# The mean of a layer norm subtracted by TensorE and copied and squared by ScalarE, and nine small loads issued by SyncE

## The chip, the cores and the metric

The kernel runs on one core of a Trainium2 chip. The time is the device time of one execution in microseconds (us), the median of several runs. A core has five engines that run side by side, each with its own instructions in order: TensorE (PE in the rows; its weight loads are PEld), VectorE (DVE), ScalarE (ACT), GpSimd (POOL) and SyncE (SP), which only issues transfers. They wait for each other at semaphores. TensorE writes to PSUM only, and GpSimd works in SBUF only.

## The reference

The input `x` is (8, 256, 32, 32): 8 images of 1024 positions with 256 channels. Twelve layers of the same kind follow each other, each with its own weights:

```python
skip = x
mu = x.mean(-1, keepdims=True)
var = ((x - mu) ** 2).mean(-1, keepdims=True)
xn = (x - mu) / jnp.sqrt(var + LN_EPS) * ln_g + ln_b
xp = jnp.einsum('bld,ed->ble', xn, pw) + pb
z = jax.nn.silu(xp)
xf = jax.nn.softplus(jnp.einsum('bld,ed->ble', xp, cfw) + cfb)
x1 = _ssm(xf, dbcw, dtpw, dtpb, alog, dp)
...                      # x2: the same on the reversed sequence, with cbw, cbb
return x1 * z + x2 * z + skip
```

`_ssm` computes `delta`, `B` and `C` from its input by two small products, and then for each of 16 states the recurrence `h = exp(delta * A) * h + delta * B * x` over the 1024 positions; the sum of `h * C` over the states, plus `x * Dp`, is its result. The mean `mu` and the variance run over the 256 channels of a position.

## The kernel before

Channels lie on the 128 partitions, in two blocks (`c` = 0, 1), and positions along the free dimension, in two halves of 512 (`h`). One image in one layer is an iteration `it`; there are 12 x 8 = 96. An iteration has 64 tiles `k` of 128x1024, one for each block, direction and state. A tile passes through the engines like this:

- ScalarE, `tile_exp` (L562): `exp(delta * A)` into one of 11 buffers `tile`, or, for the 14 tiles of an image in `SHARED` (7, 11, 15, ...), into the PSUM buffer `bv`.
- TensorE, `rep_b` (L746): the row of `B` spread over all partitions into `bv[k % 2]`. It may begin once the scan two tiles earlier is done.
- VectorE, `times_b` (L918): `bv` times `u`; for the tiles in `SHARED` GpSimd does it instead, from SBUF (L406). Then VectorE's `scan` (L934), the recurrence. VectorE takes tiles in pairs: both multiplications, then both scans.
- GpSimd, `product` (L394): the result times the row of `C`, which SyncE loads into one of four buffers `c` (`load_c`, L317).
- TensorE, `add_up` (L756): adds the tile into `y` by eight transposes, `LAG` = 5 tiles later.

The steps that make an image ready (layer norm, projections, `delta`, `u`) belong to `prepare(k, n, s)`. Every engine calls it between the tiles of the image before, and a list of constants says at which tile `k` a step stands on each engine; negative numbers lie in the image still earlier, so -3 is tile 61 of image n-2. ScalarE takes a step `AHEAD` = 3 tiles later in its own order, as it is three tiles ahead. The start of the layer norm is, in this order: 

- TensorE at `MEAN_AT` = -3, both halves: `bank[h]` gets the mean (L789, `mean_w` holds 1/256), when the image is loaded in `pre`.
- VectorE at `CENTRE_AT` = -2 and 0: `w = pre - bank[h]` (L949).
- ScalarE at `SQUARE_AT` = -1 and 1: `pre = w * w` (L582).
- TensorE at `VAR_AT` = 1 and 3: the mean of the squares (L789); then ScalarE's `rstd` (L667, L669) and GpSimd's multiplication (L414).

`bank[0]` and `bank[1]` are two halves of one PSUM tensor, `banks`, which all these steps share.

`run_layers` drives each engine: a loop over the layers, in it a loop over pairs of images, then the last pair with the weights of the next layer. ScalarE also issues the loads of weights. `load_raw(layer)` stands at the head of the loop over the layers: 13 small DMAs for the next layer (four parts of `dbc_w` into `raw_dbc`, `dtp_w`, `A_log` and seven vectors of 1 KB). `load_square` loads the three square weights into `raw_w`, a view of `yt`, in the last pair of a layer; its first call stands at `RAW_AT` = -6 ahead of tile 54.

Of the kernel before, what the change touches and what calls it, by code (L numbers as in the profile page):

```python
# [10 lines left out]
P = 128  # L11
HALF = 512
# [5 lines left out]
def conv_seq_kernel(nc, x, ln_g, ln_b, proj_w, proj_b, convf_w, convf_b, convb_w, convb_b,  # L18
# [38 lines left out]
    MEAN_AT, CENTRE_AT, SQUARE_AT = (-3, -3), (-2, 0), (-1, 1)  # L57
# [18 lines left out]
             41: (1, 0, 0), 49: (1, 0, 1), 55: (1, 1, 0), 57: (1, 1, 1)}  # L76
    AHEAD = 3
# [7 lines left out]
    with ExitStack() as ctx:  # L85
# [50 lines left out]
        raw_dbc = sb("raw_dbc", [P, D])  # L136
# [12 lines left out]
        minus = sb("minus", [P, P], BF16)  # L149
        eps = sb("eps", [P, 1])  # L150
# [20 lines left out]
        mean_ready = sem("mean_ready")  # L171
# [94 lines left out]
        def run_layers(weights, slots, prepare, begin, tail, load_raw, e, first=FIRST, alone=0):  # L266
            def no_weights(part):
                pass

            def turn(it, b, s, more, next_weights=no_weights):  # L270

                slots(it, s, first, TILES, more, next_weights, b)
                if more:
                    slots(it + 1, 1 - s, 0, first, more - 1, no_weights, b)
                else:
                    tail(it, s, b)

            load_raw(0)

            for k in range(-EARLY, alone):  # L280
                prepare(k, 0, 0)
            for part in range(PARTS):
                weights(part, 0, 0)
            for k in range(alone, TILES):
                prepare(k, 0, 0)
            for k in range(-EARLY, FIRST - first):
                prepare(k, 1, 1)
            begin()
            slots(0, 0, 0, first, 2, no_weights)
            with e.Fori(0, LAYERS - 1) as layer:  # L290
                load_raw(layer + 1)
                with e.Fori(0, NB // 2 - 1) as pair:
                    it = layer * NB + pair * 2
                    turn(it, pair * 2, 0, 2)
                    turn(it + 1, pair * 2 + 1, 1, 2)
                it = layer * NB + (NB - 2)
                turn(it, NB - 2, 0, 2, lambda part: weights(part, layer + 1, it + 2))
                turn(it + 1, NB - 1, 1, 2)
            last = (LAYERS - 1) * NB
            with e.Fori(0, NB // 2 - 1) as pair:  # L300
                it = pair * 2 + last
                turn(it, pair * 2, 0, 2)
                turn(it + 1, pair * 2 + 1, 1, 2)
            turn(last + NB - 2, NB - 2, 0, 1)
            turn(last + NB - 1, NB - 1, 1, 0)

        def nothing(*_):
            pass


        @block.sync
        def _(sp):
# [18 lines left out]
            def step(it, b, src, ahead=True):  # L331
                s = b % 2
                sp.wait_ge(c_stored, it * 32 + 32)
                for k in range(TILES):
                    if k + B_AHEAD in SHARED:
                        load_b(it, k + B_AHEAD, s)
                    load_c(it, k, s)
                    if k == LOADX_AT and ahead:
# [16 lines left out]
            for b in range(NB):  # L355
                step(b, b, x_d)
            with sp.Fori(1, LAYERS - 1) as layer:
                for b in range(NB):
                    step(layer * NB + b, b, out_d)
# [8 lines left out]
        def _(pool):  # L368
# [6 lines left out]
            nc.gpsimd.memset(mean_w[:], 1.0 / D).then_inc(consts_ready, 1)  # L375
            nc.gpsimd.memset(eps[:], EPS).then_inc(consts_ready, 1)
            pool.wait_ge(consts_clear, 3)
# [4 lines left out]
            for part in range(3):  # L382
                pool.wait_ge(consts_clear, 3 + part)
# [3 lines left out]
            pool.wait_ge(consts_clear, 6)  # L387
# [98 lines left out]
        def _(act):  # L486
            nc.scalar.preload_act_table_set(TABLES)
            act.sem_inc(da_ready, SEED)
            act.wait_ge(consts_ready, 6)
# [5 lines left out]
            def load_raw(layer):  # L495

                act.wait_ge(turned_out, layer * 4)
                act.wait_ge(vec_copied, layer)
                act.wait_ge(a_exp, layer)
                one = slice(layer, layer + 1) if isinstance(layer, int) else bass.ds(layer, 1)  # L500
                if early(layer, 1):
                    load_square(0, one)
# [4 lines left out]
                act.dma_start(raw_dtp[:, :, P - RANK:P],  # L507
                              dtp_w[one].rearrange("o (c p) r -> p (o c) r", p=P)).then_inc(raw_loaded, 16)
                act.dma_start(raw_a[:], A_log[one].rearrange("o (c p) n -> p (o c) n", p=P)).then_inc(raw_loaded, 16)
                for i, vd in enumerate((ln_g, ln_b, proj_b, convf_b, convb_b, dtp_b, D_param)):  # L510
                    act.dma_start(raw_vec[:, i, :], vd[one].rearrange("o (c p) -> p (o c)", p=P),
                                  allow_slow_non_contiguous=True).then_inc(raw_loaded, 16)

            def weights(part, layer, n):
# [10 lines left out]
                if part == RAW_AT:  # L525
                    act.wait_ge(y_back, (n - 2) * DT + 1)
                    load_square(0, one)
                if part == 0:
# [171 lines left out]
        def _(pe):  # L700
            pe.sem_inc(summed, SEED)
            pe.wait_ge(consts_ready, 6)
# [149 lines left out]
            assert W_AT + PARTS - 1 < TILES + MEAN_AT[0]  # L852
# [57 lines left out]
        def _(dve):  # L910
# [32 lines left out]
            def prepare(k, n, s):  # L943
                for h in range(NH):
                    if k == CENTRE_AT[h]:
                        dve.wait_ge(mean_ready, n * 2 + (h + 1))
                        if not early(n, 2):
                            dve.wait_ge(skip_summed, (n - 1) * (DIRS * DT))
                        nc.vector.tensor_tensor(w[s][:, :, half(h)], pre[:, :, half(h)],  # L949
                                                bank[h][:].unsqueeze(1).to_broadcast([P, DT, HALF]),  # L950
                                                ALU.subtract).then_inc(centred, 1)

            def slots(it, s, k0, k1, more, weights, b=None):
                for k in range(k0, k1, 2):
# [9 lines left out]
                    if more:  # L964
                        for i in range(2):
                            prepare(k + i, it + 1, 1 - s)
                    if more > 1:
                        for i in range(2):
                            prepare(k + i - TILES, it + 2, s)
# [4 lines left out]
            run_layers(nothing, slots, prepare, nothing, tail, nothing, dve)  # L974
# [27 lines left out]
```

## Time and profile before

| | us |
|---|---|
| median of 3 runs | 19938.45 (19933.73 to 19941.18) |
| profiled execution | 19934.59 |
| its span, first to last instruction | 19932.9 |

| engine | busy, us | share of the span |
|---|---|---|
| VectorE | 19455.5 | 98% |
| GpSimd | 19157.3 | 96% |
| TensorE, matmuls | 14528.1 | 73% |
| ScalarE | 11945.0 | 60% |

A timeline row has the start in us from the span's start, the time in us, the engine and line, the operation, what it writes and reads, how many instructions are merged in the row, and in brackets the idle time of that engine just before, with what ended it. ACTq and SPq are the queues from which ScalarE and SyncE issue DMAs. An fp32 product of 128x512 makes two records (x2).

### The profile page before, as it was taken

How to read it: one execution, taken by the hardware profiler on the slowest of the kernel's cores; microseconds unless marked ns; L12 is line 12 of the kernel's file. 1: busy time of each engine (PE TensorE's matmuls, PEld its weight loads, DVE VectorE, ACT ScalarE, POOL GpSimd, SP SyncE). 2: the span in 40 equal slices, each digit the busy share in tenths (PEclk: the TensorE clock that was granted, in tenths of full speed). 3: DMA queues.
4: the chain of work that ended last, by engine and by line, in shares of the span. 5: the costliest groups of instructions: out<-in, count | busy, mean ns of one | idle time of the engine just before them, and what ended most of it. 6: DMA issues, size and time to landing. Idle time of an engine off the chain costs nothing.

```text
span 19932.9 us, 254164 instructions
## 1 busy us (share of the span) xinstructions
PE 14528.1 (73%) x76704; PEld 9891.2 (50%) x76704; DVE 19455.5 (98%) x11328; ACT 11945.0 (60%) x12793; POOL 19157.3 (96%) x8468
## 2 busy tenths in 40 slices
PE   7777777777777777777777777777777777777776
PEld 4454544445554454554545444445545454455454
DVE  7999999999999999999999999999999999999999
ACT  6565655656556565665656656565565656656564
POOL 7999999999999999999999999999999999999999
PEclk8999999999899899999999999999998999999998
DMA  6777777777777777777777777777777777777776
GB/s 213 229 235 228 232 233 228 234 229 236 227 230 236 225 235 233 226 235 230 236 228 234 233 225 236 228 233 232 228 236 224 235 234 228 234 229 235 230 235 215
DMA packets 1241817, 4594.63 MB, mean 231 GB/s; under 512 B 164480, under 2 KB 175232, under 8 KB 1191040
## 3 DMA queue, kind: packets, MB, share of 16 engines
q1 hardware_dynamic: 1106560, 4035.41, 59.3%
q0 software_dynamic: 82944, 503.35, 12.6%
q10 hardware_dynamic: 50688, 36.88, 0.7%
q8 instruction: 694, 11.37, 0.2%
q14 instruction: 931, 7.63, 0.1%
HBM read 4046.61 MB, written 134.22 MB: 210 GB/s over the span
## 4 chain that ended last, share of the span: by engine, by line
issue 46%; DVE 31%; PE 15%; ACT 5%; DVEq 1%; POOL 1%; ACTq 1%; DMA 0%; POOLq 0%
DVE tile L934 17%; DVE bv L918 11%; PE y L756 6%; PE bank L789 5%; PE bv L746 4%; ACT tile L562 2%; DVE w L949 1%; ACT pre L570 1%; ACT bv L562 1%; POOL tile L394 1%; ACT xf L567 1%; DVE z L941 1%; DVE yt L941 1%; PE bank L777 0%; DVEq L917 0%
## 5 line engine op out<-in xcount | busy, mean ns | idle before, releaser
L394 POOL TENSOR_TENSOR tile<-tile,c 128x1024 f32<-128x1024 f32 x6144 | 14669.4, 2486 | 670.1 <-DVE tile L934 572.4
L934 DVE TENSOR_TENSOR_SCAN tile<-tile,bv 128x1024 f32<-128x1024 f32 x4800 | 10775.0, 2275 | 138.7
L756 PEld LDWEIGHTS y<-ident,tile 128*128 128x128 f32 x49152 | 6530.2, 156 | 1125.5 <-issue 359.5
L756 PE MATMUL y<-ident,tile 128*128 128x128 f32 x49152 | 7068.6, 298 | 5.6 <-POOL tile L394 5.6
L746 PE MATMUL bv<-parts,select 128*128 128x512 bf16 x9600 | 3320.4, 432 | 5107.4 <-DVE tile L934 5092.9
L918 DVE TENSOR_TENSOR bv<-u,bv 128x1024 f32<-128x1024 f32 x4800 | 5720.0, 1214 | 118.9 <-PE bv L746 102.9
L562 ACT ACTIVATE tile<-delta,a_step 128x1024 f32<-128x1024 f32 x4800 | 5339.6, 1141 | 129.9 <-PE y L756 115.9
L746 PEld LDWEIGHTS bv<-parts,select 128*128 128x128 bf16 x9600 | 687.2, 104 | 7045.1 <-DVE tile L934 6808.2
L562 ACT ACTIVATE bv<-delta,a_step 128x1024 f32<-128x1024 f32 x1344 | 1504.4, 1119 | 3526.9 <-DVE tile L934 3354.2
L406 POOL TENSOR_TENSOR v<-u,v 128x1024 f32<-128x1024 f32 x1344 | 3347.3, 2491 | 0.0
L934 DVE TENSOR_TENSOR_SCAN tile<-bv,v 128x1024 f32<-128x1024 f32 x1344 | 3044.2, 2265 | 108.9 <-ACT bv L562 104.7
L789 PE MATMUL bank<-z,wt 128*128 128x512 f32 x3072 | 1399.2, 593 | 3.6 <-ACT xf L567 2.8
L589 ACT ACTIVATE z<-bank,pbias 128x512 f32<-128x512 f32 x384 | 263.6, 686 | 1086.1 <-PE bank L789 1086.1
L566 ACT ACTIVATE pre<-bank,vec 128x512 f32<-128x512 f32 x768 | 523.5, 682 | 583.5 <-PE bank L789 307.1
L789 PEld LDWEIGHTS bank<-z,wt 128*128 128x128 f32 x3072 | 546.9, 190 | 512.3 <-issue 505.1
L789 PE MATMUL bank<-pre,mean_w 128*128 128x512 f32 x1536 | 733.9, 611 | 8.2 <-DMA pre<-in_x_dram 6.1
L849 PE MATMUL bank<-dbc,wt_dbc 128*128 128x512 f32 x1536 | 728.8, 597 | 2.5 <-ACT parts L640 2.2
L566 ACT ACTIVATE tmp<-bank,vec 128x512 f32<-128x512 f32 x768 | 523.5, 682 | 333.7 <-PE bank L849 298.8
L789 PE MATMUL bank<-w,wt 128*128 128x512 f32 x1536 | 720.2, 602 | 1.3 <-ACT wt L546 1.3
L615 ACT COPY dbc<-bank 128x512 f32<-128x512 f32 x384 | 213.4, 581 | 749.9 <-PE bank L789 749.8
L582 ACT ACTIVATE pre<-w 128x1024 f32<-128x1024 f32 x192 | 203.3, 1059 | 690.5 <-DVE w L949 690.5
L567 ACT ACTIVATE delta<-bank,vec 128x512 f32<-128x512 f32 x768 | 527.9, 687 | 0.0
(74 smaller groups left out, 10264.3 us busy)
## 6 DMA issues: line engine op xcount, KB each, us to landing
c<-c_rows SPq DMA_DIRECT2D x6144, 512.0 KB, 4.7
v<-c_rows SPq DMA_DIRECT2D x1344, 512.0 KB, 5.9
w<-pre POOLq DMA_DIRECT2D x96, 1024.0 KB, 11.0
xf<-tmp POOLq DMA_DIRECT2D x96, 1024.0 KB, 11.8
delta<-pre POOLq DMA_DIRECT2D x96, 1024.0 KB, 10.7
delta<-tmp POOLq DMA_DIRECT2D x96, 1024.0 KB, 10.8
pre<-out_dram SPq DMA_DIRECT2D x88, 1024.0 KB, 6.8
out_dram<-z POOLq DMA_DIRECT2D x96, 512.0 KB, 9.1
```

The costliest lines, as they stand in the source:

```text
L394: nc.gpsimd.tensor_tensor(tile_of(k)[:], tile_of(k)[:], c_sb[k % NC][:], ALU.mult).then_inc(p_ready, 1)
L406: nc.gpsimd.tensor_tensor(v, u_of(d, s)[:, c, :], v, ALU.mult).then_inc(vp_ready, 1)
L562: nc.scalar.activation(to[:], delta_of(d, s)[:, c, :], ACT.Exp, scale=a_step[s][:, c, n:n + 1]).then_inc(da_ready, 1)
L566: nc.scalar.activation(scratch[j][:, e, half(h)], bank[i % 2][:], ACT.Abs, bias=bias).then_inc(abs_done, 1)
L567: nc.scalar.activation(to[:, e, half(h)], bank[i % 2][:], ACT.Relu, bias=bias).then_inc(done, 1)
L746: mm = pe.matmul(bv[k % 2][:, half(h)], select[:, n:n + 1].to_broadcast([P, P]), parts_of(d, s)[:, half(h)], start=True, stop=True)
L756: mm = pe.matmul(y[:, chunk(q)], tile_of(k)[:, chunk(q)], ident[:], is_transpose=True, start=(k % HALF_TILES == 0 and q % (CHUNKS // NH) = ...
L789: mm = pe.matmul(dst[:], lhs(c), rhs[:, c, half(h)], start=(c == 0), stop=(c == DT - 1))
L849: pe.matmul(bank[i % 2][:], wt_dbc[:, DT + e, :], dbc[:, half(h)], start=True, stop=True).then_inc(dtp_ready, 1)
L918: nc.vector.tensor_tensor(bv[k % 2][:], u_of(d, s)[:, c, :], bv[k % 2][:], ALU.mult).then_inc(v_ready, 1)
L934: nc.vector.tensor_tensor_scan(h, a, b, 0.0, ALU.mult, ALU.add).then_inc(h_ready, 1)
L941: nc.vector.tensor_tensor(to, banks[:], z[s][:, c, :], ALU.mult).then_inc(gated, 1)
```

## The change

The mean is no longer formed by itself. TensorE multiplies `pre` by a matrix that is the identity minus 1/256 on the diagonal block (`centre`) and minus 1/256 elsewhere (`minus_mean`), so that `bank[0]` and `bank[1]` hold both channel blocks of one half, already centred: four fp32 products for each half where two formed its mean. ScalarE copies `banks` to `w` and writes its square to `pre`, both out of PSUM. The two halves follow each other, as both need both banks: TensorE does the second at tile -1 and waits for the first half's square. VectorE's `prepare` is gone.

Of the small loads, those of `dtp_w`, `A_log` and the vectors are issued by SyncE, one behind each `load_c` of tiles 20 to 28 in the second image of a layer. The four parts of `dbc_w` follow ScalarE's first `load_square`; `raw_dbc` becomes a part of `yt`. For layer 0 ScalarE still issues them all.

```diff
-    MEAN_AT, CENTRE_AT, SQUARE_AT = (-3, -3), (-2, 0), (-1, 1)
+    CENTRE_AT, SQUARE_AT = (-3, -1), (-3, -1)
...
+    RAW_STEP, RAW_SLOT = 1, 20
...
-        raw_dbc = sb("raw_dbc", [P, D])
+        raw_dbc = yt[:, DT * D:DT * D + D]
...
+        minus_mean = sb("minus_mean", [P, 1])
+        centre = sb("centre", [P, P])
...
             with e.Fori(0, LAYERS - 1) as layer:
-                load_raw(layer + 1)
...
+        def load_part(e, i, one):
+
+            if i < N_VEC:
+                load = e.dma_start(raw_vec[:, i, :], vectors[i][one].rearrange("o (c p) -> p (o c)", p=P),
+                                   allow_slow_non_contiguous=True)
+            elif i == N_VEC:
+                load = e.dma_start(raw_dtp[:, :, P - RANK:P], dtp_w[one].rearrange("o (c p) r -> p (o c) r", p=P))
+            elif i == N_VEC + 1:
+                load = e.dma_start(raw_a[:], A_log[one].rearrange("o (c p) n -> p (o c) n", p=P))
+            load.then_inc(raw_loaded, 16)
...
+            def next_raw(layer, i):
+
+                if i == 0:
+                    sp.wait_ge(turned_out, layer * 4)
+                    sp.wait_ge(vec_copied, layer)
+                    sp.wait_ge(a_exp, layer)
+                load_part(sp, i, slice(layer, layer + 1) if isinstance(layer, int) else bass.ds(layer, 1))
...
                     load_c(it, k, s)
+                    if next_layer is not None and b == RAW_STEP and RAW_SLOT <= k < RAW_SLOT + RAW_PARTS:
+                        next_raw(next_layer, k - RAW_SLOT)
...
+            nc.gpsimd.memset(minus_mean[:], -1.0 / D).then_inc(consts_ready, 1)
+            nc.gpsimd.memset(centre[:], -1.0 / D).then_inc(consts_clear, 1)
...
+            nc.gpsimd.affine_select(out=centre[:], in_=centre[:], compare_op=ALU.not_equal, fill=1.0 - 1.0 / D,
+                                    base=0, pattern=[[-1, P]], channel_multiplier=1).then_inc(consts_ready, 1)
...
                 if part == RAW_AT:
                     act.wait_ge(y_back, (n - 2) * DT + 1)
                     load_square(0, one)
+                    load_dbc(one)
...
                     if k == SQUARE_AT[h]:
-                        act.wait_ge(centred, n * 2 + (h + 1))
-                        nc.scalar.activation(pre[:, :, half(h)], w[s][:, :, half(h)], ACT.Square).then_inc(squared, 1)
+                        act.wait_ge(centre_ready, n * 2 + (h + 1))
+                        if not early(n, 2):
+                            act.wait_ge(skip_summed, (n - 1) * (DIRS * DT))
+                        both = banks[:].rearrange("p (c t) -> p c t", c=DT)
+                        nc.scalar.copy(w[s][:, :, half(h)], both).then_inc(centred, 1)
+                        nc.scalar.activation(pre[:, :, half(h)], both, ACT.Square).then_inc(squared, 1)
...
-                    if k == MEAN_AT[h]:
+                    if k == CENTRE_AT[h]:
                         pe.wait_ge(x_loaded, (n + 1) * 16)
-                        pe.wait_ge(dtp_out, n * (2 * FILLS))
-                        if not early(n, 2):
-                            pe.wait_ge(gated, (n - 2) * DT + 1)
-                        over_channels(bank[h], lambda c: mean_w[:].to_broadcast([P, P]), pre, h).then_inc(mean_ready, 1)
+                        if h:
+                            pe.wait_ge(squared, n * 2 + h)
+                        else:
+                            pe.wait_ge(dtp_out, n * (2 * FILLS))
+                            if not early(n, 2):
+                                pe.wait_ge(gated, (n - 2) * DT + 1)
+                        for e in range(DT):
+                            for c in range(DT):
+                                mm = pe.matmul(bank[e][:], centre[:] if c == e else minus_mean[:].to_broadcast([P, P]),
+                                               pre[:, c, half(h)], start=(c == 0), stop=(c == DT - 1))
+                        mm.then_inc(centre_ready, 1)
                     if k == VAR_AT[h]:
-                        pe.wait_ge(squared, n * 2 + (h + 1))
-                        pe.wait_ge(centred, n * 2 + (h + 1))
+                        pe.wait_ge(squared, n * 2 + NH)
...
-            def prepare(k, n, s):
-                for h in range(NH):
-                    if k == CENTRE_AT[h]:
-                        dve.wait_ge(mean_ready, n * 2 + (h + 1))
-                        if not early(n, 2):
-                            dve.wait_ge(skip_summed, (n - 1) * (DIRS * DT))
-                        nc.vector.tensor_tensor(w[s][:, :, half(h)], pre[:, :, half(h)],
-                                                bank[h][:].unsqueeze(1).to_broadcast([P, DT, HALF]),
-                                                ALU.subtract).then_inc(centred, 1)
```

## Rows read from the trace of the kernel before

**Rows 1.** The page's part 1: busy us (share of the span) and instructions.

```profile
PE 14528.1 (73%) x76704; PEld 9891.2 (50%) x76704; DVE 19455.5 (98%) x11328; ACT 11945.0 (60%) x12793; POOL 19157.3 (96%) x8468
```

**Rows 2.** Waits, whole span: who waited for whom, us, times, longest.

```profile
DVE tile L934 <- ACT bv L562: 104.7, 24, 10.6
DVE bv L918 <- PE bv L746: 102.9, 308, 1.6
```

**Rows 3.** Groups by line and shape: count, busy us, mean ns, idle before and releasers.

```profile
L394 POOL TENSOR_TENSOR tile<-tile,c 128x1024 f32<-128x1024 f32 x6144 | 14669.4, 2486 | 670.1 <-DVE tile L934 572.4 <-DMA c<-c_rows 84.7
...
L949 DVE TENSOR_TENSOR w<-pre,bank 128x1024 f32<-128x1024 f32 x192 | 229.6, 1196 | 97.8 <-PE bank L789 97.8
...
L677 ACT COPY yt<-y 128x1024 f32<-128x1024 f32 x192 | 192.8, 1004 | 8.3 <-PE y L756 8.3
```

**Rows 4.** Timeline of ScalarE at the turn of a layer.

```profile
5108.90 0.69 ACT L589 ACTIVATE z<-bank,pbias 128x512 f32<-128x512 f32 x1 [1.03 <-PE bank L789]
5111.75 1.76 ACTq L505 DMA_DIRECT2D raw_dbc<-in_L_conv_dbc_w_dram  x3
...
5119.41 1.12 ACT L562 ACTIVATE bv<-delta,a_step 128x1024 f32<-128x1024 f32 x1 [9.83 <-issue]
```

**Rows 5.** Timeline of VectorE at the same turn.

```profile
5121.11 2.29 DVE L934 TENSOR_TENSOR_SCAN tile<-bv,v 128x1024 f32<-128x1024 f32 x1 [8.17 <-ACT bv L562]
```

**Rows 6.** Timeline of VectorE from the end of one image.

```profile
7338.50 1.20 DVE L949 TENSOR_TENSOR w<-pre,bank 128x1024 f32<-128x1024 f32 x1
7339.61 2.35 DVE L918 TENSOR_TENSOR bv<-u,bv 128x1024 f32<-128x1024 f32 x2
7341.88 4.46 DVE L934 TENSOR_TENSOR_SCAN tile<-tile,bv 128x1024 f32<-128x1024 f32 x2
7346.25 1.20 DVE L949 TENSOR_TENSOR w<-pre,bank 128x1024 f32<-128x1024 f32 x1
```

**Rows 7.** Timeline of TensorE in the same stretch.

```profile
7334.63 3.60 PE L789 MATMUL bank<-pre,mean_w 128*128 128x512 f32 x8
7338.06 0.59 PE L746 MATMUL bv<-parts,select 128*128 128x512 bf16 x2
...
7339.37 0.59 PE L746 MATMUL bv<-parts,select 128*128 128x512 bf16 x2
```

**Rows 8.** Timeline of TensorE, the mean group of two other images.

```profile
5056.05 4.46 PE L789 MATMUL bank<-pre,mean_w 128*128 128x512 f32 x8
...
6921.82 3.60 PE L789 MATMUL bank<-pre,mean_w 128*128 128x512 f32 x8
```

**Rows 9.** Timeline of VectorE in the second of these.

```profile
6927.37 1.20 DVE L949 TENSOR_TENSOR w<-pre,bank 128x1024 f32<-128x1024 f32 x1
```

**Rows 10.** Windows: length, engines' busy us, then granted clock, DMA share, GB/s.

```profile
7331.40:7334.60 3.20, 3.20 (x17) 3.20 (x16) 3.10 (x3) 1.68 (x2) 3.20 (x3) 0.52 1.03 225
7334.60:7338.10 3.50, 3.50 (x11) 1.50 (x10) 3.50 (x2) 2.59 (x3) 3.50 (x3) 1.00 0.95 291
```

**Rows 11.** Timeline of ScalarE in the stretch of Rows 6.

```profile
7339.73 1.06 ACT L582 ACTIVATE pre<-w 128x1024 f32<-128x1024 f32 x1 [2.54 <-DVE w L949]
...
7347.48 1.06 ACT L582 ACTIVATE pre<-w 128x1024 f32<-128x1024 f32 x1 [4.61 <-DVE w L949]
```

**Rows 12.** Timeline of ScalarE behind the first load of square weights.

```profile
4812.86 1.00 ACT L640 CAST parts<-bank 32x1024 bf16<-32x1024 f32 x1 [3.62 <-PE bank L782]
```

**Rows 13.** Timeline of ScalarE at an ordinary turn of the pair loop.

```profile
5532.31 1.12 ACT L562 ACTIVATE bv<-delta,a_step 128x1024 f32<-128x1024 f32 x1 [2.27 <-issue]
```

**Rows 14.** DMA issues: count, KB each, median us from issue to landing.

```profile
c<-c_rows SPq DMA_DIRECT2D x6144, 512.0 KB, 4.7
...
raw_vec<-in_L_conv_ln_g_dram ACTq DMA_DIRECT2D x12, 1.0 KB, 5.0
...
raw_vec<-in_L_conv_D_param_dram ACTq DMA_DIRECT2D x12, 1.0 KB, 3.3
```

**Rows 15.** Timeline of TensorE at the start of the run.

```profile
98.29 3.67 PE L789 MATMUL bank<-pre,mean_w 128*128 128x512 f32 x8 [1.45 <-ACT delta L567]
```

More of the change, by code:

```diff
@@ L170, in conv_seq_kernel @@
         stored = [sem(f"stored{c}") for c in range(DT)]
-        mean_ready = sem("mean_ready")
+        centre_ready = sem("centre_ready")
         centred = sem("centred")
@@ L276, in turn @@
                     tail(it, s, b)
-            load_raw(0)
+            load_raw()
             for k in range(-EARLY, alone):
@@ L308, in nothing @@
             pass
+        vectors = (ln_g, ln_b, proj_b, convf_b, convb_b, dtp_b, D_param)
+        RAW_PARTS = N_VEC + 2
+        def load_part(e, i, one):
[7 more added lines that the diff above has]
+            load.then_inc(raw_loaded, 16)
         @block.sync
@@ L329, in load_x, with step @@
                 sp.dma_start(pre[:], src[b]).then_inc(x_loaded, 16)
-            def step(it, b, src, ahead=True):
+            def next_raw(layer, i):
[4 more added lines that the diff above has]
+                load_part(sp, i, slice(layer, layer + 1) if isinstance(layer, int) else bass.ds(layer, 1))
+            def step(it, b, src, ahead=True, next_layer=None):
                 s = b % 2
@@ L355, in _ @@
             for b in range(NB):
-                step(b, b, x_d)
+                step(b, b, x_d, True, 1)
             with sp.Fori(1, LAYERS - 1) as layer:
                 for b in range(NB):
-                    step(layer * NB + b, b, out_d)
+                    step(layer * NB + b, b, out_d, True, layer + 1)
             last = (LAYERS - 1) * NB
@@ L382, in _ @@
             for part in range(3):
-                pool.wait_ge(consts_clear, 3 + part)
+                pool.wait_ge(consts_clear, 4 + part)
                 nc.gpsimd.affine_select(out=select[:], in_=select[:], compare_op=ALU.not_equal, fill=1.0,
@@ L386, in _ @@
                                         channel_multiplier=1).then_inc(consts_clear, 1)
-            pool.wait_ge(consts_clear, 6)
+            pool.wait_ge(consts_clear, 7)
             pool.sem_inc(consts_ready, 1)
@@ L488, in _ @@
             act.sem_inc(da_ready, SEED)
-            act.wait_ge(consts_ready, 6)
+            act.wait_ge(consts_ready, 8)
             def load_square(j, one):
@@ L493, in load_square, with load_dbc @@
                 act.dma_start(raw_w[:], wd[one].rearrange("o (c p) d -> p (o c) d", p=P)).then_inc(square_loaded, 16)
[L495 to L502, printed above, removed]
+            def load_dbc(one):
                 rows = dbc_w[one].rearrange("o e d -> (o e) d")
@@ L506, in load_raw @@
                 act.dma_start(raw_dbc[3 * BC:3 * BC + RANK, :], rows[0:RANK, :]).then_inc(raw_loaded, 16)
[L507 to L512, printed above, removed]
+            def load_raw():
+                load_square(0, slice(0, 1))
+                load_dbc(slice(0, 1))
+                for i in range(RAW_PARTS):
+                    load_part(act, i, slice(0, 1))
             def weights(part, layer, n):
@@ L701, in _ @@
             pe.sem_inc(summed, SEED)
-            pe.wait_ge(consts_ready, 6)
+            pe.wait_ge(consts_ready, 8)
             def weights(part, layer, n):
@@ L850, in prepare @@
                                       start=True, stop=True).then_inc(dtp_ready, 1)
-            assert W_AT + PARTS - 1 < TILES + MEAN_AT[0]
+            assert W_AT + PARTS - 1 < TILES + CENTRE_AT[0]
             due, at = [], -LAG
@@ L963, in slots @@
                             finish(it - 1, 1 - s, 1)
[L964 to L969, printed above, removed]
             def tail(it, s, b):
                 finish(it, s, 1)
-            run_layers(nothing, slots, prepare, nothing, tail, nothing, dve)
+            run_layers(nothing, slots, nothing, nothing, tail, nothing, dve)
 _INS = ['x'] + ['L0_conv_' + n for n in ('ln_g', 'ln_b', 'proj_w', 'proj_b', 'convf_w', 'convf_b', 'convb_w',
```

2 lines of the change are left out of this document (1 added, 1 removed).

## The prediction

> **What bounds the kernel now.** I read the busy times first [rows 1]: VectorE is busy for 19455.5 of 19932.9 us, GpSimd for 19157.3, the other two are well below. A share says only who is nearly full, so next come the waits. VectorE waits for hardly anybody: 104.7 us in all for ScalarE's exponentials, 102.9 us for TensorE's products in `bv` [rows 2]. GpSimd waits 572.4 us for VectorE's scans [rows 3]. So VectorE sets the pace, and GpSimd follows with some 5 us to spare in each of the 96 images. A VectorE instruction that goes is worth its whole time, unless another engine is late at that very place. Most of the 104.7 us lies at 11 places, one in each of the first 11 layers, where the loop over the layers turns: 5.06 to 10.55 us, 94.5 us together; one of them stands in [rows 4, 5].
>
> **What leaves VectorE.** L949 runs 192 times at 1196 ns [rows 3]. VectorE's instructions overlap a little, so its price is the distance to the next start, 7338.50 to 7339.61: 1.11 us [rows 6]. Two for each image, and 94 images lie in the steady part (two belong to the start): 94 x 2 x 1.11 = 209 us. GpSimd's 5 us an image are more than the 2.2 that VectorE would gain, so GpSimd doesn't become the bound; its lag grows by those 2 us.
>
> **What TensorE gets.** Today one group of eight records forms the mean of both halves: 3.60 us [rows 7]. Afterwards a group of that size centres one half, so the first group stands where the mean stood and costs nothing new; a second is added two tiles later. TensorE runs in order, and behind each group stand the products (L746) that VectorE needs for its next tile. Do they come in time once VectorE no longer spends 1.11 us on L949?
>
> First half, in the image of [rows 6, 7]: the last scan ends at 7338.50. The product for the next tile starts at 7338.06, right behind the mean group, and takes 0.59: ready at 7338.65, 0.15 us late. The one after starts at 7339.37, ready at 7339.96; VectorE, which begins its multiplication at 7338.65 and takes 1.13, wants it at 7339.78: 0.18 late. So L949 covers 0.33 us of lateness that will then be seen. 54 of the 94 images look like this. In 27 the group starts 5.55 us ahead of L949 rather than 3.87 [rows 8, 9], and nothing is late. In 13 it takes 4.46 us [rows 8], 0.86 longer, so 1.2 us is seen. Together 54 x 0.33 + 13 x 1.2 = 33 us. The group is slow where TensorE's clock is: in the 3.2 us ahead of this mean group the granted clock was 0.52, that is the lower of its two levels (1.2 GHz) for nearly all of it, after a wait for the scan; in the group it was 1.00 (2.4 GHz) [rows 10]. Bounds: nothing is late (0), or all of the first half's gain is lost (94 x 1.11 = 104 us). I take 33, by the rows of the kind itself.
>
> Second half: the new group waits until ScalarE has emptied both banks. ScalarE was idle for 2.54 us ahead of today's first square [rows 11], so it takes the first half as soon as it is there: centred at 7338.23, a copy of 1.00 (the nearest row is L677, also out of PSUM [rows 3]) and a square of 1.06 [rows 11], done at 7340.3. TensorE gets there at about 7340.7 and so doesn't wait. The group lasts until 7344.3, the product for the tile after next 0.59 more: 7344.9. VectorE wants it after a multiplication and two scans, at 7345.5 (7339.96 + 1.12 + the 4.37 between 7341.88 and 7346.25 [rows 6]). The cover is 0.6 us; once it is gone, each us of lateness costs 94 us. The second copy and square end at about 7346.4; today the second square starts only at 7347.48 [rows 11], so variance and normalisation don't come later.
>
> **What ScalarE gets.** One copy for each half, 192 x 1.00 us, on an engine that is busy for 60% [rows 1]. The wait moves: ScalarE now waits for TensorE ahead of the copy, with the exponentials of the next two tiles queued behind. The first of them, done by 7341.5, is wanted by the second scan at 7343.3. Priced at nothing; a square at 1.06 and a copy at 1.00 are the two ends for the copy, and either leaves that so. The Trainium skill, "ScalarE: Activation LUTs", section "Rules for kernel authors", speaks against this move: simple arithmetic belongs on VectorE, which it puts at up to about three times as fast per element in bf16. In fp32 and with a PSUM operand the rows here show 1.00 us on ScalarE against 1.20 on VectorE.
>
> **What moves to SyncE.** At the turn of a layer ScalarE issues 13 small loads: from 5111.75 it does that until its next exponential at 5119.41, which follows 9.83 us of "issue" [rows 4], and VectorE's scan stands 8.17 us for it [rows 5]. Four of the loads go to a place ahead of the layer's last turn, where ScalarE then idles 3.62 us for TensorE [rows 12]; issuing them takes some 2.3 us (three take 1.76 [rows 4]), so it is hidden. The other nine go to SyncE, spread over nine tiles of each layer's second image. What remains at the turn is the loop itself: at an ordinary turn the same exponential follows 2.27 us of "issue" [rows 13], and VectorE waits up to 1 us for it. So 94.5 - 11 x 0.8 = 86 us are won; bounds 75 and 95.
>
> On SyncE each of the nine stands between two loads of `c`, which land after 4.7 us; the small ones land after 3.3 to 5.0, the first of the vectors after 5.0 [rows 14]. With four buffers GpSimd wants a `c` three products after its issue, 3 x 2.39 us (14669.4 by 6144), and its waits for it are 84.7 us in the whole run [rows 3]. Priced at nothing. The other end: each load holds up the next `c` by its own landing, GpSimd loses 5.0 - 2.5 us nine times, 23 us a layer; TensorE adds a product up five tiles after its scan, some 16 us, so up to 14 us of such a lag would reach VectorE, 11 x 14 = 150 us. The Trainium skill, "DMA: Bandwidth & Descriptors", section "Issuing engines are not separate DMA queues", holds that issuing from another engine saves only the sequencer's time, usually small beside the transfer. By that rule this part would bring nearly nothing and the sum would be near 19772; the 9.83 us of "issue" speak against it.
>
> **The start.** For the first two images the second group can't begin before the first half is copied and squared: one more group, 3.67 us [rows 15], and 2.1 to 3.2 us of ScalarE each time, about 13 us in all; bounds 5 and 20.
>
> **The sum.** The profiled execution took 19934.6 us, its span 19932.9; the median of the runs is 19938.5, 0.02% more, so one sum serves for both. 19934.6 - 209 + 33 - 86 + 13 = 19686; I say 19690. By the bounds without SyncE's: 19934.6 - 209 - 95 + 5 = 19636 and 19934.6 - 209 + 104 - 75 + 20 = 19775.
>
> **Rivals.** *TensorE takes back the first half*: the lateness that L949 covers is 1.1 us in every image, because the group runs at the low clock more often once VectorE presses. For it: 0.52 in [rows 10]; against: the 27 images without any. 19934.6 - 209 + 104 - 86 + 13 = 19757, chance 12%.
>
> *The layer's turn stays*, since the wait there is the loop and not the issuing, or since the loads on SyncE cost as much through `c`. For it: the pause of 2.27 us at every turn; against: 13 issues in a row inside the wait. 19772, up to 19840 with SyncE's high end; chance 12%. The rule on issuing engines would end here.
>
> *Slow copies on ScalarE*: the second group is late from a copy of 1.6 us on, and each further us costs 94. For it: no row of a copy into `w`; against: every ScalarE row of this size lies near 1 us. At 2 us 19725, chance 2%. The rule on ScalarE, taken as 3 x 1.20 us, an estimate, would give some 19840.
>
> *Slower than before*: both groups run at the low clock, 7.0 us in place of 3.5. The product behind the first is then 3.6 us late; the second starts at 7343.7 and ends at 7350.7, its product 2.5 us late. 6.1 us lost against 2.2 gained: 94 x 3.9 = 367 us, and with the other terms 19934.6 + 367 - 86 + 13 = 20230. It turns slower than before from 3.0 us lost an image. For it: this stretch has the low clock in it; against: in 81 of 94 mean groups the clock was back, and the 13 lose only 0.86. Chance 5%.
>
> **How the numbers follow.** The forecast with its own spread, 19640 to 19750, has 66%; the first two rivals 24%, slow copies 2%, the slower case 5%; 3% are left for something that brings the time back to that of before. The range 19635 to 19795 holds the forecast and nearly all of the first two rivals. About 0.2%, 40 us, is what a measurement of this kernel can tell from no change: faster 92%, same 3%, slower 5%.
>
> **What will show it.** VectorE's busy time falls by about 215 us, to 19240, with no writes of `w` left. Its wait for ScalarE at L934 falls from 104.7 to about 20 us. Its wait for TensorE at L918 rises from 102.9 to about 140 us; over 200 would be the first rival or the low clock, which the granted clock in the centring groups tells apart. GpSimd's wait for VectorE falls to about 320 us, and its wait for `c` stays near 85; above 200 the loads on SyncE are in the wrong. ScalarE's copies into `w` take 1.0 us. The prediction is wrong if the time lies outside 19635 to 19795, and wrong in its reasons if these waits don't move as said.

## The result, and the profile after

The changed kernel takes 19806.61 us (median of 6 runs, 19788.35 to 19809.59), the kernel before 19939.98 us beside it (6 runs): a ratio of 0.993, 95% interval 0.9918 to 0.9943. That is 133 us gained where 250 were forecast, and outside the range of 19635 to 19795. The profiled execution took 19806.0 us, its span is 19804.3.

The page of the changed kernel, part 1 (busy us and instructions, as in [rows 1]) and the second line of part 4 (shares of the chain that ended last, by line):

```profile
PE 14712.6 (74%) x77472; PEld 9919.7 (50%) x77472; DVE 19253.0 (97%) x11136; ACT 12106.7 (61%) x12985; POOL 19166.2 (97%) x8471
...
DVE tile L968 16%; DVE bv L952 11%; PE y L784 6%; PE bv L774 4%; POOL tile L424 4%; PE bank L817 4%; DMA w<-pre 3%; DMA c<-c_rows 2%; PE bank L834 1%; POOL v L436 1%; ACT tile L586 1%; DVE z L975 1%; DVE yt L975 1%; ACT bv L586 0%; ACT pre L594 0%
```

VectorE's busy time fell by 202.5 us, close to the 215 foretold. But it was busy for 98% of the span and is now busy for 97%: part of what it no longer works it now waits. The chain says behind what: `DMA w<-pre` holds 3% of it, and GpSimd's products 4%.

Groups by line of the changed kernel (count | busy us, mean ns | idle before), which answer to L949 and L677 in [rows 3]:

```profile
L610 ACT ACTIVATE pre<-bank 128x1024 f32<-128x1024 f32 x192 | 197.0, 1026 | 0.0
L609 ACT COPY w<-bank 128x1024 f32<-128x1024 f32 x192 | 195.6, 1019 | 500.9 <-PE bank L834 500.9
```

The copy takes 1.019 us and the square 1.026, as supposed.

Waits of the changed kernel (us in all, times, longest), which answer to [rows 2] and to the idle time in [rows 3]; L952, L968 and L424 are the former L918, L934 and L394:

```profile
POOL tile L424 <- DVE tile L968: 408.0, 285, 2.2
...
DVE bv L952 <- PE bv L774: 322.8, 365, 118.5
...
PE bank L817 <- DMA w<-pre: 131.9, 81, 3.3
POOL tile L424 <- DMA c<-c_rows: 106.1, 132, 2.4
...
DVE tile L968 <- ACT bv L586: 43.3, 42, 2.7
```

The wait for the exponentials fell from 104.7 to 43.3 us. That for TensorE's products, without the 118.5 of the start, rose from 102.9 to 204.3. A third one was not in the prediction at all: TensorE waits 131.9 us, in 81 of the 96 images, for the transfer `w<-pre`. In the kernel before the same line reads:

```profile
PE bank L789 <- DMA w<-pre: 21.4, 28, 2.4
```

`w<-pre` is the accumulating DMA of 1 MB that finishes the softplus of one direction in `w` (`xs_of`). GpSimd issues it at `XS_AT[0]` = 24, behind product 24 in its own order. TensorE reads `w` in the group at `DBC_AT[0]` = 29, and behind that group stands the product for VectorE's tile 32. One image (number 38) in the kernel before, timeline of all engines, rows of VectorE, GpSimd and TensorE that make this chain:

```profile
7829.17 4.46 DVE L934 TENSOR_TENSOR_SCAN tile<-tile,bv 128x1024 f32<-128x1024 f32 x2
...
7835.24 1.09 POOL L418 DMA_DIRECT2D w<-pre  x1
...
7847.26 3.69 PE L789 MATMUL bank<-w,wt_dbc 128*128 128x512 f32 x8 [1.09 <-DMA w<-pre]
...
7850.79 0.59 PE L746 MATMUL bv<-parts,select 128*128 128x512 bf16 x2
...
7851.55 2.41 DVE L918 TENSOR_TENSOR bv<-u,bv 128x1024 f32<-128x1024 f32 x2
```

and the same image in the changed kernel:

```profile
7778.22 4.46 DVE L968 TENSOR_TENSOR_SCAN tile<-tile,bv 128x1024 f32<-128x1024 f32 x2
...
7786.26 1.20 POOL L448 DMA_DIRECT2D w<-pre  x1
...
7797.97 3.69 PE L817 MATMUL bank<-w,wt_dbc 128*128 128x512 f32 x8 [2.75 <-DMA w<-pre]
...
7801.50 0.59 PE L774 MATMUL bv<-parts,select 128*128 128x512 bf16 x2
...
7802.13 2.54 DVE L952 TENSOR_TENSOR bv<-u,bv 128x1024 f32<-128x1024 f32 x2 [1.45 <-PE bv L774]
```

Count from the start of scan 24, the first row. Before, GpSimd issues the transfer 6.07 us later, TensorE already waits 1.09 us for it, and the product is ready (7850.79 + 0.59 = 7851.38) 0.17 us ahead of VectorE's multiplication at 7851.55, which follows no wait. After, the transfer is issued 8.04 us behind that scan, 1.97 later. Of these, 1.66 us reach TensorE's group (19.75 us behind the scan, 18.09 before). The cover, the time by which the product was early, was 0.17 us; VectorE waits 1.45 us, nearly all of the rest.

Where the time went, by the tile at which VectorE waits (its idle time counted over its whole timeline, us):

| place | before | after |
|---|---|---|
| start | 97.8 | 118.5 |
| tile 0, for TensorE's product | 4.1 | 25.7 |
| tile 15, for the exponential: the layers' turns | 94.5 | 9.7 |
| tile 15, for the exponential: other turns | 10.2 | 28.5 |
| tile 32, for TensorE's product behind `w<-pre` | 0 | 77.2 |

The five rows make +53 and the busy time -202.5, together -149.5. The span fell by 128.6, so some 21 us of waiting were added elsewhere, in small pieces; the largest additions are 7 us each, at tiles 8 and 9 and at tile 46.

At the turn of a layer, timeline of ScalarE and VectorE in the changed kernel, the place of [rows 4, 5]:

```profile
5085.50 1.12 ACT L586 ACTIVATE bv<-delta,a_step 128x1024 f32<-128x1024 f32 x1 [4.27 <-DVE tile L968]
...
5086.83 2.29 DVE L968 TENSOR_TENSOR_SCAN tile<-bv,v 128x1024 f32<-128x1024 f32 x1 [1.50 <-ACT bv L586]
```

The scan stands 1.50 us where it stood 8.17.

### The profile page after: what moved, and what is told of

Read it like the earlier page. It is cut to its first block, busy times and chain, and to the rows that moved or that the text cites. A ratio compares the mean times of both kernels' runs of the same rounds, so it can differ in the third digit from the quotient of the medians.

```text
span 19804.3 us, 255322 instructions
## 1 busy us (share of the span) xinstructions
PE 14712.6 (74%) x77472; PEld 9919.7 (50%) x77472; DVE 19253.0 (97%) x11136; ACT 12106.7 (61%) x12985; POOL 19166.2 (97%) x8471
## 4 chain that ended last, share of the span: by engine, by line
issue 43%; DVE 28%; PE 15%; POOL 5%; DMA 5%; ACT 2%; DVEq 1%; POOLq 0%; ACTq 0%
DVE tile L968 16%; DVE bv L952 11%; PE y L784 6%; PE bv L774 4%; POOL tile L424 4%; PE bank L817 4%; DMA w<-pre 3%; DMA c<-c_rows 2%; PE bank L834 1%; POOL v L436 1%; ACT tile L586 1%; DVE z L975 1%; DVE yt L975 1%; ACT bv L586 0%; ACT pre L594 0%
## 5 line engine op out<-in xcount | busy, mean ns | idle before, releaser
L424 POOL TENSOR_TENSOR tile<-tile,c 128x1024 f32<-128x1024 f32 x6144 | 14711.6, 2499 | 524.5 <-DVE tile L968 408.0
L968 DVE TENSOR_TENSOR_SCAN tile<-tile,bv 128x1024 f32<-128x1024 f32 x4800 | 10775.1, 2275 | 142.8 <-ACT bv L586 5.1
L784 PEld LDWEIGHTS y<-ident,tile 128*128 128x128 f32 x49152 | 6407.7, 154 | 1092.1 <-issue 307.4
L784 PE MATMUL y<-ident,tile 128*128 128x128 f32 x49152 | 6939.8, 294 | 2.6 <-POOL tile L424 2.6
L774 PE MATMUL bv<-parts,select 128*128 128x512 bf16 x9600 | 3263.0, 425 | 4764.4 <-DVE tile L968 4748.5
L952 DVE TENSOR_TENSOR bv<-u,bv 128x1024 f32<-128x1024 f32 x4800 | 5724.6, 1213 | 351.0 <-PE bv L774 322.8
L968 DVE TENSOR_TENSOR_SCAN tile<-bv,v 128x1024 f32<-128x1024 f32 x1344 | 3044.2, 2265 | 43.5 <-ACT bv L586 38.2
L617 ACT ACTIVATE z<-bank,pbias 128x512 f32<-128x512 f32 x384 | 264.2, 688 | 1109.9 <-PE bank L817 1109.9
L609 ACT COPY w<-bank 128x1024 f32<-128x1024 f32 x192 | 195.6, 1019 | 500.9 <-PE bank L834 500.9
L817 PE MATMUL bank<-w,wt_dbc 128*128 128x512 f32 x768 | 390.4, 655 | 132.0 <-DMA w<-pre 131.9
## 6 DMA issues: line engine op xcount, KB each, us to landing
w<-pre POOLq DMA_DIRECT2D x96, 1024.0 KB, 11.2
```

The lines of the kernel that those rows point to most:

```text
L424: nc.gpsimd.tensor_tensor(tile_of(k)[:], tile_of(k)[:], c_sb[k % NC][:], ALU.mult).then_inc(p_ready, 1)
L774: mm = pe.matmul(bv[k % 2][:, half(h)], select[:, n:n + 1].to_broadcast([P, P]), parts_of(d, s)[:, half(h)], start=True, stop=True)
L784: mm = pe.matmul(y[:, chunk(q)], tile_of(k)[:, chunk(q)], ident[:], is_transpose=True, start=(k % HALF_TILES == 0 and q % (CHUNKS // NH) = ...
L817: mm = pe.matmul(dst[:], lhs(c), rhs[:, c, half(h)], start=(c == 0), stop=(c == DT - 1))
L952: nc.vector.tensor_tensor(bv[k % 2][:], u_of(d, s)[:, c, :], bv[k % 2][:], ALU.mult).then_inc(v_ready, 1)
L968: nc.vector.tensor_tensor_scan(h, a, b, 0.0, ALU.mult, ALU.add).then_inc(h_ready, 1)
```

## The experiments

**The theory.** VectorE's two subtractions an image were also pauses in which GpSimd caught up. Without them GpSimd is further behind at tile 24, issues `w<-pre` later, and the product for tile 32 is late. GpSimd's lag (start of a product less the end of its scan, mean of images 3 to 93 counted from 0) speaks for it: at tile 24 it was 1.06 us and is 2.69; at tile 48 it is 0.16 in both, so it grows afresh in each image. It grows where the subtractions stood: from tile 48 to tile 0 of the next image by 4.85 us where it was 3.93, and from tile 0 to tile 12 it rises by 0.36 where it fell by 0.64. Each stretch had one subtraction, and each has lost about its 1.1 us. **The rivals.** TensorE itself is later because it has a group more; or the loads on SyncE hold up `c`, and GpSimd with it. The runs, each against the kernel before on the same chip:

| run | made from | median us | ratio, 95% |
|---|---|---|---|
| e1_loads_only | before | 19838.71 | 0.9945 (0.9931 to 0.9958) |
| e2_nine_loads_back | after | 19899.31 | 0.9974 (0.9965 to 0.9983) |
| e3_sum_one_tile_earlier | after | 19696.28 | 0.9874 (0.9859 to 0.9889) |
| e4_before_sum_one_tile_later | before | 20175.45 | 1.0114 (1.0098 to 1.0129) |
| e5_two_half_products | after | 19667.35 | 0.9861 (0.9846 to 0.9876) |
| e6_before_half_products | before | 20013.64 | 1.0033 (1.0021 to 1.0044) |
| e7_norm_earlier_too | e3 | 19696.72 | 0.9878 (0.9863 to 0.9893) |
| e8_store_earlier_too | e3 | 19696.11 | 0.9880 (0.9865 to 0.9896) |
| e9_before_store_earlier | before | 19970.01 | 1.0018 (1.0009 to 1.0027) |
| e10_before_sum_one_tile_earlier | before | 19938.82 | 1.0002 (0.9993 to 1.0011) |

**The loads alone (e1).** The kernel before with only the loads moved. It is the changed kernel with the centring put back on VectorE; a part of the difference to it:

```diff
-    CENTRE_AT, SQUARE_AT = (-3, -1), (-3, -1)
+    MEAN_AT, CENTRE_AT, SQUARE_AT = (-3, -3), (-2, 0), (-1, 1)
...
-            run_layers(nothing, slots, nothing, nothing, tail, nothing, dve)
+            run_layers(nothing, slots, prepare, nothing, tail, nothing, dve)
```

> The kernel before with the loads alone moved (nine to SyncE, four ahead of the layer's last turn); VectorE still subtracts the mean. If the wait at the turn of a layer is the issuing, as the prediction has it, 86 us of the 94.5 go: 19940 - 86 = 19854, and VectorE's wait for ScalarE at the scan falls from 104.7 to about 20 us. If the loop itself is the wait, or the loads on SyncE cost as much, the time stays at 19940. By the theory formed from the trace of the changed kernel (GpSimd's larger lag delays the transfers that it issues) the wait for the transfer that sums w stays near the 21 us of before here, as no time was taken from VectorE at the image's turn.

Measured: 107 us under the kernel before (19946.2 in this comparison; the interval is 84 to 138 us). Waits of this kernel:

```profile
PE bank L813 <- DMA w<-pre: 24.1, 32, 2.5
DVE tile L958 <- ACT bv L586: 16.0, 18, 2.6
```

Moving the loads brings its whole forecast of 86 us: all of VectorE's waiting at tile 15 falls from 108.7 to 22.5 us. The wait for `w<-pre` stays about as it was, and the lag at tile 24 is 1.05 us, that of the kernel before. So the loads are not what delays the transfer. The centring, put on top of that, brings only 0.9945 - 0.993 = 0.0015 of the time, some 30 us (the two intervals leave about 35 either way), where its terms sum to 209 - 33 - 13 = 163.

**Nine loads back at the layer's turn (e2).** The other way round: the change, with ScalarE issuing the nine loads again.

```diff
-            load_raw()
+            load_raw(0)
...
             with e.Fori(0, LAYERS - 1) as layer:
+                load_raw(layer + 1)
...
-                step(b, b, x_d, True, 1)
+                step(b, b, x_d)
```

> The changed kernel with the nine loads again issued by ScalarE at the turn of the layer (the four of dbc_w stay where the change put them). If issuing is the wait: nine of the 13 issues last from 5114.15 to 5119.1, about 5 us, so VectorE's wait for ScalarE rises by 11 x 4 to 11 x 6 us, and the time by 40 to 65: 19850 to 19870. If the small loads on SyncE cost as much as they save, the time stays near 19807 or falls, with GpSimd's wait for c lower than 106 us.

Measured: 93 us over the changed kernel, more than the 40 to 65 expected. Waits:

```profile
PE bank L824 <- DMA w<-pre: 137.9, 74, 3.5
DVE tile L975 <- ACT bv L593: 117.6, 43, 10.3
```

The wait for the exponentials is back, by 74 us at the layers' turns, and VectorE's wait at tile 32 is 105.6 us where it was 77.2. The wait for `w<-pre` and a lag of 2.61 us at tile 24 are there without a single small load on SyncE. The rival with SyncE falls.

**The sum one tile earlier (e3) and later (e4).** One constant is changed, in the changed kernel:

```diff
-    XS_LOG_AT, XS_AT = ((22, 22), (26, 27)), (24, 29)
+    XS_LOG_AT, XS_AT = ((22, 22), (26, 27)), (23, 29)
```

> The changed kernel with GpSimd's first summing transfer (w<-pre) issued behind the product of tile 23 and not of tile 24. Theory of the lag: GpSimd runs 1.6 us later at tile 24 than before, so this transfer lands too late for TensorE's tile 29, whose products VectorE then misses at tile 32 (77 us). One product earlier is about 2.4 us, more than the 1.6: TensorE's wait for the transfer falls from 132 us to under 40, VectorE's wait at tile 32 from 77 to under 20, the time to about 19745. Theory of TensorE (the second centring group and the clock make it late): the waits stay and the time is 19807.

and in the kernel before, the other way:

```diff
-    XS_LOG_AT, XS_AT = ((22, 22), (26, 27)), (24, 29)
+    XS_LOG_AT, XS_AT = ((22, 22), (26, 27)), (25, 29)
```

> The kernel before with the same transfer one tile later (behind the product of tile 25). Theory of the lag: the transfer goes out about 2.4 us later, more than the 1.6 us of the changed kernel, so with VectorE's subtraction still in place the same wait appears: TensorE's wait for the transfer rises from 21 us to 150 to 300, VectorE waits 80 to 200 us at tile 32, the time is 20020 to 20140. Theory of TensorE: nothing of this needs the second group, so the time stays at 19940.

Measured: e3 is 110 us under the changed kernel, where some 60 were expected; e4 is 229 us over the kernel before, more than expected. Waits of e3:

```profile
DVE bv L952 <- PE bv L774: 220.4, 280, 119.0
DVE tile L968 <- ACT bv L586: 45.2, 40, 3.2
...
PE bank L817 <- DMA w<-pre: 2.5, 1, 2.5
```

Waits of e4:

```profile
DVE bv L918 <- PE bv L746: 312.5, 388, 5.3
...
PE bank L789 <- DMA w<-pre: 204.7, 88, 3.8
```

In e3 the centring groups are all there, TensorE's wait for `w<-pre` is gone, and with it VectorE's wait at tile 32: the rival with TensorE's longer work falls. The gain is more than these 77 us. Of the rest, 10 us are less waiting at tile 0 and 8 us less busy time of VectorE, and what makes up the remainder was not followed up. In e4 nothing is centred differently, and 206.0 us of waiting stand at tile 32. The place of this one issue is enough to make the loss, in either kernel.

**The same step in the kernel before (e10)** shows whether e3 is only a better constant:

```diff
-    XS_LOG_AT, XS_AT = ((22, 22), (26, 27)), (24, 29)
+    XS_LOG_AT, XS_AT = ((22, 22), (26, 27)), (23, 29)
```

> The kernel before with the summing transfer one tile earlier, the edit that took 110 us from the changed kernel. Theory of the lag: here there is nothing to win, as VectorE loses next to nothing at tile 32: TensorE's wait for the transfer falls from 21 us to under 5, the time stays within 15 us of 19943. If the edit is good by itself and has nothing to do with the change, it brings some 100 us here too.

Measured: no difference. Waits:

```profile
DVE bv L918 <- PE bv L746: 107.6, 315, 2.7
...
POOL tile L394 <- ACT pre L574: 99.0, 91, 1.8
```

There GpSimd, less behind, reaches the issue ahead of ScalarE's softplus and waits 99.0 us for it (15.0 in e3), and VectorE waits no less than before. So 24 was a fitting place for the lag of the kernel before, and no longer is after the change.

**GpSimd with less to do (e5, e6).** Both kernels leave out half of the columns of two of GpSimd's products by `u`. In the changed kernel, and then in the kernel before:

```diff
-                nc.gpsimd.tensor_tensor(v, u_of(d, s)[:, c, :], v, ALU.mult).then_inc(vp_ready, 1)
+                cols = slice(0, HALF) if k in (7, 11) else slice(0, T)
+                nc.gpsimd.tensor_tensor(v[:, cols], u_of(d, s)[:, c, cols], v[:, cols], ALU.mult).then_inc(vp_ready, 1)
```

> The changed kernel in which GpSimd multiplies only half of the columns of two of its 14 B products (tiles 7 and 11); the other halves are left out. It takes about 2.3 us of work from GpSimd in each image, ahead of tile 24, and leaves every transfer at its place. Theory of the lag: GpSimd is at tile 24 as early as before the change, so TensorE's wait for the transfer falls from 132 us to under 50 and VectorE's at tile 32 from 77 to under 25; the time is about 19735. If only the place of the transfer matters and not GpSimd's lag, or if TensorE's second group is the cause, the time stays at 19807.

> The same two half products left out in the kernel before: what less work on GpSimd is worth where VectorE is not held by it. Theory of the lag: next to nothing, since there VectorE loses almost nothing at tile 32: 19930 to 19945. If the shorter products help VectorE in another way, the time falls here by about as much as in the changed kernel (60 us or more).

Measured: GpSimd's busy time falls by 207 us in e5, its lag at tile 24 from 2.69 to 1.00 us. The time falls by 139 us against the changed kernel, more than expected. Waits of e5:

```profile
PE bank L818 <- DMA w<-pre: 20.1, 37, 2.6
...
DVE tile L969 <- ACT bv L587: 8.0, 18, 0.8
```

So the lag itself, without the place of the issue being touched, is what makes the transfer late. That ScalarE's turns became short as well was not expected. e6, with the same work left out, is 69 us *slower* than the kernel before, against every expectation. Its waits:

```profile
DVE tile L935 <- ACT bv L563: 164.9, 32, 11.4
...
PE bank L790 <- DMA w<-pre: 3.8, 5, 2.5
```

The transfer is early there, as it should be. What grew is VectorE's wait for the exponential at the turns, from 104.7 to 164.9 us; 48 of these 60 us lie at the turns inside a layer.

**What sets ScalarE's pause at a turn (e7 to e9).** At the ordinary turns of images 2 and 4 of a layer ScalarE is silent between the second half of `z` (L617) and the exponential of tile 15, for 2.53 us on average before, 3.51 after, 3.78 in e3, 2.30 in e5 and 5.11 in e6 (the expectations below have these pauses some 0.12 us longer, and the store that much later). Two suspects were tried. First the layer norm, whose normalisation stands closer to the turn:

```diff
-    VAR_AT, RSTD_AT, NORM_AT = (1, 3), (2, 4), (5, 7)
+    VAR_AT, RSTD_AT, NORM_AT = (1, 3), (2, 4), (4, 6)
```

> The changed kernel with the summing transfer one tile earlier, as in the run that gave 19696, and in addition GpSimd's two normalising multiplications one tile earlier (tiles 4 and 6, not 5 and 7). Theory of the lag: projections and ScalarE's z come later than before at the turns of the loops because GpSimd's normalisation is later by its lag; one product earlier makes that good, so VectorE's wait for ScalarE falls from 45 us to under 25, the time to about 19670 to 19680. If the turn of the loop alone is that wait, it stays at 45 and the time at 19696.

Measured: the time of e3, and a wait for the exponentials of 43.7 us against 45.2. That suspect falls. The second is the store `out_dram<-yt`, which GpSimd issues next to the turn: 0.98 us behind the second `z` before, 2.56 after, 1.27 ahead of it in e6. It was moved by one product, in e3 and in the kernel before:

```diff
-    COPY_AT, BACK_AT, FINISH_AT, OUT_AT = (36, 4), (39, 7), (41, 9), (45, 11)
+    COPY_AT, BACK_AT, FINISH_AT, OUT_AT = (36, 4), (39, 7), (41, 9), (45, 10)
```

> The changed kernel with the summing transfer one tile earlier, and GpSimd's accumulating store out_dram<-yt one tile earlier as well (behind the product of tile 10, not 11). Theory of the turn: ScalarE's pause at a turn of the loop depends on when this store goes out: in the traces so far 2.4 to 2.7 us where it goes out 0.4 to 1.1 us after the turn, 3.6 to 3.9 where it is 2.7 to 3.2, 5.2 where it is 1.2 us ahead. One product earlier brings it from 3.2 to about 0.9 us after the turn: pauses of about 2.5 us, VectorE's wait for ScalarE falls from 45 us to under 20, the time from 19696 to 19665 to 19680. If the store has nothing to do with it, the wait stays near 45 and the time at 19696.

> The kernel before with that store one tile earlier. Theory of the turn: it then goes out about 1.2 us ahead of the turn, as in the run of before with two half products, so the pauses grow from 2.65 to about 5 us, VectorE's wait for ScalarE from 105 to about 165 us, the time to about 20000. If it was GpSimd's smaller load that lengthened them there, the time stays at 19940.

Measured: e8 has the time of e3, with the store 2.2 us nearer to the turn and a pause of 3.58 us for 3.78; the wait for the exponentials is 41.6 us, where under 20 were expected. e9 is 35 us slower than the kernel before, where some 60 were expected. Its waits:

```profile
DVE tile L934 <- ACT bv L562: 98.5, 22, 9.7
...
DVE tile L934 <- PE y L756: 22.8, 11, 2.4
```

All of VectorE's waiting at tile 15 is 129.1 us in e9, where 108.7 stood before, and the pause is 3.78 us. So moving that store alone changes the pause in one kernel and hardly in the other. That the store has a part in it is shown in e9; as the one thing that sets the pause it falls with e8.

The traces hold a closer sign. One DMA queue, q14 in part 3 of the page, carries instructions, in packets of 8 KB. At each of the 24 turns such a packet lands within the pause. Take the last that lands at least 1 us ahead of the exponential: behind the second `z` it lands after 0.95 us on average before, 2.00 after, 2.29 in e3, 0.89 in e5, 3.73 in e6 and 2.39 in e9, and the exponential follows it by 1.4 to 1.6 us on average in each. So the pause looks like a wait for code, as long as that packet is late. No run tests this, and what makes the packet late stays open.

The fastest version that computes everything is the change with the summing transfer one tile earlier, e3: 19696.28 us, a ratio of 0.9874 (0.9859 to 0.9889) to the kernel before.

## Why the prediction was wrong, step by step

**What leaves VectorE** was right: 202.5 us of busy time (215 forecast), no write of `w` left.

**The step that failed** stands at the end of that part: GpSimd "doesn't become the bound; its lag grows by those 2 us". The first half holds: GpSimd still waits 408.0 us for scans (320 forecast). So nearly does the second: the lag at tile 24 grew by 1.63 us. The lag was then priced at nothing, as if only a bound could cost time. But GpSimd's order also holds the accumulating transfers, and the one at tile 24 had hardly any cover: TensorE waited for it 28 times already. After the change VectorE waits 77 us at tile 32 behind it, and mending that one place gives back 110 us in e3. The sign was in the trace of the kernel before: among TensorE's waits, `DMA w<-pre` stands third.

**TensorE's first half** was right in kind: VectorE's wait at tile 0 rose by 21.6 us, forecast 33. **The second half** kept its cover; at the boundary of one image, timeline of TensorE, ScalarE and VectorE in the changed kernel:

```profile
2372.27 1.02 PE L834 MATMUL bank<-pre,centre 128*128 128x512 f32 x2
...
2375.70 0.59 PE L774 MATMUL bv<-parts,select 128*128 128x512 bf16 x2
2375.90 1.02 ACT L609 COPY w<-bank 128x1024 f32<-128x1024 f32 x1 [2.99 <-PE bank L834]
...
2377.43 2.33 DVE L952 TENSOR_TENSOR bv<-u,bv 128x1024 f32<-128x1024 f32 x2
```

The product behind the second group is ready at 2376.29, and VectorE takes it, for tile 2, at 2377.43 without a wait; in no image does it wait there. The group lasts 3.43 us to the next product, as long as the mean group with the clock at 1.00 [rows 7, 10]. Some 20 of the 192 groups last 4.2 to 4.3 us, at a granted clock of 0.81, and none behind the start comes near the 7.0 of the slower rival.

**ScalarE** was right: 1.019 us for a copy against 1.0, and slow copies did not come. (One price of that rival does not follow from its own terms: with 94 us for each us over 1.6, a copy of 3.6 us gives 19686 + 2.0 x 94 = 19874, not 19840. Also, 572.4 us of GpSimd's waiting are 6.0 an image, not 5. Neither changes the forecast.) In fp32 and with an operand in PSUM the copy takes 1.019 us on ScalarE, the subtraction, another operation, 1.196 on VectorE [rows 3]. The rule of the Trainium skill, "ScalarE: Activation LUTs", section "Rules for kernel authors", that simple arithmetic belongs on VectorE, puts its factor of up to three at bf16, and this pair of rows shows none like it.

**The loads** were right at the layers' turns: 94.5 us became 9.7, where 11 x 0.8 = 8.8 had been left over; and GpSimd's wait for `c` is 106.1 us, well below the 200 that would have spoken against SyncE. The Trainium skill, "DMA: Bandwidth & Descriptors", section "Issuing engines are not separate DMA queues", puts the gain of another issuing engine at the sequencer's time alone, usually small beside the transfer. A single issue is small beside its transfer here too: three take 1.76 us [rows 4], and such a load lands after 3.3 to 5.0 us [rows 14]. What counted was that 13 stood in a row ahead of an exponential that VectorE waited for: in e1, 86 us of waiting at the turns go, and 107 us of the run. Not foreseen was that the ordinary turns got longer by 18 us.

**The start** cost 21 us, forecast 13 with bounds of 5 and 20: just outside.

**The rivals.** The sign to tell the first rival by, a wait for TensorE over 200 us, appeared (204.3). Yet the rival was not what happened: the added waiting lies mostly at tile 32, behind `w<-pre`, and not behind the centring. With that one step mended (e3), the time is 19696, 6 us from the forecast; part of that is luck, as e3 waits 40.1 us for exponentials at tile 15 where some 19 were expected (8.8 at the layers' turns and 10.2 as before at the others), and 11 us more than before at tile 0 instead of 33.

## What to carry to other kernels

When an engine off the path falls further behind, follow its own order to the transfers and signals it issues: 1.6 us more lag on GpSimd cost 77 us of waiting at one tile here, and issuing the one DMA that stands behind its products a tile earlier gave back 110. Look in the trace for waits that are small but frequent (21.4 us in 28 places): they mark chains with little cover, on which a shift is soon paid for. And when work leaves the engine that sets the pace, its pauses leave too; constants that place steps of other engines have to be fitted again.

## What was not expected of the hardware

Less work on GpSimd made the kernel slower: e6 leaves out 193 us of GpSimd's work and takes 69 us more, while the same edit in the changed kernel gains 139. ScalarE's pause at the turn of its loop is not a constant: 2.3 to 5.1 us on average between kernels whose ScalarE programs at that place differ little. It goes with the landing of an instruction packet (0.89 us behind the second `z` in e5, 3.73 in e6); why that is late was not settled.

Nor was it expected how long an accumulating DMA of 1 MB is under way: `w<-pre` lands 11.2 us after its issue, as the median of all 96 (part 6 of the page), and after 11.0 before. A product on GpSimd takes 2.4 us and the group that needs the transfer stands five tiles behind its issue, some 16 us by the mean of 3.2 us a tile; with a lag of 2.69 us and the product ahead of the issue, no more than 11 us are left for it.
